# Gated delta attention with a ternary feed-forward on 8 cores: v's turn ahead of the 128-token level, a convolution tap behind the 16-token masks, output norms and spread behind the inverse's products, and POOL's weight remainder in four parts

## Chip, cores and metric

One Trainium2 chip. The same program runs on all 8 cores, each on 2 of the 16 sequences. The metric is device time in microseconds (us) of the slowest core. Engines: PE (TensorE; PEld is its weight load), DVE (VectorE), ACT (ScalarE), POOL (GpSimd), SP (SyncE, which issues the transfers).

## What is computed

For x of 16 sequences, 256 tokens, 256 channels, with xn the layer norm of x, the result is x + attention(xn) + ffn(xn). All is float32.

```python
q, k, v = (silu(short_conv4(xn @ W)) for W in (Wq, Wk, Wv))     # 16 heads of 128
g    = exp(-softplus(xn @ Wfa @ Wfb + dt_bias) * exp(A_log))    # decay per key channel
beta = sigmoid(xn @ Wb)
q, k = l2norm(q) * 128 ** -0.5, l2norm(k)
# per head, per token t:
S = S * g[t][:, None]
S = S + k[t][:, None] * ((v[t] - k[t] @ S) * beta[t])[None]
o[t] = q[t] @ S
out = (rmsnorm(o) * norm_w * sigmoid(xn @ Wga @ Wgb)) @ Wo
# ffn: silu(xn @ ternary(W_up)) * (xn @ ternary(W_gate)) @ ternary(W_down)
```

## The kernel before

Each core holds 512 tokens (2 sequences of 2 chunks of 128) and walks over the 16 heads. The recurrence is not run token by token. Inside each 256-token sequence the decayed products of keys with keys and of queries with keys are built by levels of h = 1, 2, 4, 8, 16, 32, 64 and 128 tokens: at each level PE multiplies the later half of each 2h block with the earlier half (`level`, `level64`, `level128`), DVE scales `KQ` by the decay `G` for the next level (`up` on DVE, semaphores `kq2` to `kq128`), POOL scales `KL` and halves `G` (`up` on POOL, `kl2` to `kl128`), and DVE masks the products into `L` and `AQc` (`masks`, `ev1` to `ev32`). A level's matmuls wait for both `kq` and `kl` of that level. A triangular inverse T is then built by the same doubling (PE `inv_m` and `inv_t`, ACT copies `M`, DVE updates `Tm` and transposes it to `Tt`), and solved against v (`solve_0`, `solve_x`, `solve_1`), which gives the output of a head (`output`).

The heads are a software pipeline. A step has the units a (its levels 2 to 128), b (the head before a: inverse, solve, output), c (the head after a: projections, convolutions, its level 1), d (two before a: output norm), and e (two after a: its weights, and the gate projection `proj_g`). The order on each engine is written out by hand in its own `step`; engines meet only at semaphores. Nothing is reordered at run time, so an instruction that waits holds all behind it on its engine. a, b, c, d and e all exist in the steps 2 to 13. The ternary feed-forward fills step 0. In step 15 and behind it there are no projections left.

Names and places that matter below:
- PE `v_turn` (line 418): four transposes of `vv` (v after the convolution) into bank `bG`, read by ACT's `v_norm`.
- PE `level128` (line 454): needs `kq128` (DVE line 1148, 128x256) and `kl128` (POOL line 1465, 128x128).
- PE `out_norms` (line 556) sums `osq` over channels, which POOL adds up at line 1475 (`os_ok`); `spread` (line 563) spreads the result over partitions, from POOL's `rr` (line 1496).
- Projections run in three passes on high and low parts of the weights: `whi` (ACT line 941, a copy of `wraw`) and `wlo` = `wraw` - `whi` (POOL line 1502, `split`, semaphore `wh_lo`). `wraw` has 7 blocks of 128 columns: one for the gate, two each for k, q and v. `W_F, W_K, W_Q, W_V = 0, 1, 3, 5` are their first blocks. SP loads the next head's `wraw` behind `wh_lo` of the one before.
- DVE's convolution taps are `conv(c, n, j)` (line 1112). `inv_t` on DVE is lines 1195 and 1198, and 1200 and 1202 at h = 32.

Of the kernel before, what the change touches and what calls it, by code (L numbers as in the profile page):

```python
# [7 lines left out]
F32 = mybir.dt.float32  # L8
F32R = mybir.dt.float32r
U32 = mybir.dt.uint32  # L10
ALU = mybir.AluOpType
# [3 lines left out]
P = 128  # L15
# [6 lines left out]
KT = HID // P  # L22
# [66 lines left out]
def build(nc, x_d, wh_d, wgb_d, sm_d, wfg_d, wb_d, wo_d, nw_d, wup_d, wgt_d, wdn_d, const_d, out_d):  # L89

    ctx = ExitStack()
    with ctx:  # L92
# [44 lines left out]
        def free_slots(h0, n):  # L137
# [59 lines left out]
        S = {}  # L197
# [15 lines left out]
                      "og_ok"],  # L213
            "POOL": ["wh_lo", "g_sum", "os_ok", "kl2", "kl4", "kl8", "kl16", "kl32", "kl64", "kl128", "nh_ok",
                     "mb0", "mb1", "mb2", "wo_ok", "rr_ok"],
# [149 lines left out]
        def _(pe):  # L365
# [9 lines left out]
            def proj_g(u, p):  # L375

                now(pe, u, "wh_lo")
                before(pe, u, "g_read")
                older(pe, u, "v_norm")
                three(bG, W_F, fh[:, :], fl[:, :], p, True, True).then_inc(S["proj_g"], 1)  # L380

            def proj(u, n, t, p):

                bnk, w0 = {"k": (bX, W_K), "q": (bY, W_Q), "v": (bfirst_v if u.h == 0 else bX, W_V)}[n]
                if t == 0:
                    if n == "v":
                        if u.h > 0:
                            now(pe, u, "cv3_k")
                    else:
                        before(pe, u, {"k": "cv3_v", "q": "ev0"}[n])  # L390
                last = three(bnk, w0 + t, xh[:, t, :], xl[:, t, :], p, t == 0, t == KT - 1)
                if t == KT - 1:
                    last.then_inc(S[f"proj_{n}"], 1)
# [173 lines left out]
            def step(a, b, c, d, e, p):  # L567
# [12 lines left out]
                for h in LEVELS[1:]:  # L580
                    if b:
                        inv_m(b, 1 - p, h)
                    if h == 2:
                        dense(fill[h][0])
                        level_outputs(a.h, "before lv2")
                    level(a, h)
                    if d and h == 2:
                        out_norms(d)
                    if h > 2:
                        dense(fill[h][0])  # L590
                    if d and h == 4:
                        spread(d)
                    spare(a.h, h)
                    level_outputs(a.h, f"m{h}")
                    if b:
                        inv_t(b, h)
                    dense(fill[h][1])
                    level_outputs(a.h, f"t{h}")
# [4 lines left out]
                if b:  # L603
                    inv_t64(b)
                if a:
                    level128(a)
                spare(a.h, 64)
                if b:
                    solve_0(b, 1 - p)
                v_turn(a, b, c)  # L610
                if c:
# [489 lines left out]
        def _(ve):  # L1101
# [126 lines left out]
            def step(a, b, c, d, e, p):  # L1228
# [11 lines left out]
                for h in LEVELS[1:]:  # L1240
                    up(a, h)
                    if h == 2 and d:
                        out_norms(d)
                    if c:
                        between(fill[h][0])
                    if b:
                        inv_t(b, h)
                    masks(a, p, h)
                    spare(a.h, h)
                    if h == 4 and d:  # L1250
# [192 lines left out]
        def _(gp):  # L1443
# [53 lines left out]

            def split(u, p):

                now(gp, u, "wh_hi")  # L1500
                older(gp, u, "proj_v")
                GT(wlo[p][:, :], wraw[:, :], whi[p][:, :].bitcast(F32), ALU.subtract).then_inc(S["wh_lo"], 1)  # L1502

            def step(a, b, c, d, e, p):
# [19 lines left out]
                if e:  # L1524
                    split(e, p)
                if c and a.h == 0:
# [3 lines left out]
                if c:  # L1530
                    up(c, 1)
                    scaled_masks(c, 0)
                if b:
                    out_squares(b, 1 - p)
# [92 lines left out]
```

## Time and profile before

| | us |
|---|---|
| median of 3 runs, slowest core | 530.42 (529.62 to 530.58) |
| profiled execution, its own time | 532.74 |
| span of its slowest core (core 4) | 531.0 |
| spans of all 8 cores | 521.0 to 531.0 |
| PE busy, core 4 | 467.6 (88%) |
| DVE busy, core 4 | 407.1 (77%) |
| ACT and POOL busy, core 4 | 336.4 (63%) and 324.2 (61%) |

The span runs from the first to the last instruction of the slowest core. Busy shares are means over a feed-forward stage, the twelve full steps and an end without projections. The granted clock of TensorE has two levels, 1.00 (2.4 GHz) and 0.50 (1.2 GHz), and is averaged over a stretch.

### The profile page before, as it was taken

To read this page: it belongs to the slowest core of one execution; us is meant where nothing else is said; L and a number is where in the kernel's file an instruction comes from. 1 tells how busy PE (TensorE), PEld (TensorE's weight loads), DVE (VectorE), ACT (ScalarE), POOL (GpSimd) and SP (SyncE) were. 2 spreads that over 40 slices of the span, in tenths; PEclk is the share of its full clock that TensorE was granted. 3 is DMA by queue.
4 is the path that set the end of the run, shared out by engine and by line. 5 is a ranking of instruction groups with operands and counts; after the bars stand their busy time and mean duration, and the time that the engine had idled before them with its cause. 6 is when DMAs were issued, how large, how long until landed. Compare 5 with 4: busy or idle time off the path is not lost. (4 is left out here: it accounts for less than half of the span.)

```text
span 531.0 us, 22546 instructions; the slowest of 8 cores (521.0 to 531.0 us)
## 1 busy us (share of the span) xinstructions
PE 467.6 (88%) x9298; PEld 359.3 (68%) x9298; DVE 407.1 (77%) x921; ACT 336.4 (63%) x701; POOL 324.2 (61%) x422
## 2 busy tenths in 40 slices
PE   1867688899999999999999999999999999999995
PEld 1556576676767676767676767677767676777674
DVE  5997776969898989798989897979797989754212
ACT  2455484667777777677777776767677776614120
POOL 2046584758686868586868685858586868461101
PEclk9978789979999999899999998989899999999996
DMA  8910001010101010101010101010101000000001
GB/s 243 314 41 2 1 1 36 9 36 6 40 7 38 9 37 9 37 9 37 9 38 7 38 9 38 8 37 8 38 5 41 3 8 9 2 4 6 2 2 41
DMA packets 6437, 16.83 MB, mean 32 GB/s; under 512 B 960, under 2 KB 3136, under 8 KB 5824
## 3 DMA queue, kind: packets, MB, share of 16 engines
q1 hardware_dynamic: 6336, 15.39, 9.1%
q8 instruction: 75, 1.23, 0.9%
q14 instruction: 26, 0.21, 0.1%
HBM read 14.86 MB, written 0.52 MB: 29 GB/s over the span
## 5 line engine op out<-in xcount | busy, mean ns | idle before, releaser
L1457 POOL TENSOR_TENSOR G<-G 128x256 f32<-128x256 f32 (+2 forms) x96 | 66.8, 695 | 73.0 <-PE bank L437 47.7
L1112 DVE SCALAR_TENSOR_TENSOR acc<-bank,smalls,acc 128x510 f32<-128x510 f32 x144 | 106.4, 739 | 4.7 <-ACT acc L802 3.4
L1148 DVE TENSOR_TENSOR KQ<-KQ,G 128x512 f32<-128x512 f32 (+1 forms) x112 | 83.9, 749 | 17.3 <-PE bank L446 11.1
L1465 POOL TENSOR_TENSOR KL<-KL,G 128x256 f32<-128x256 f32 x96 | 70.5, 734 | 4.7 <-PE bank L446 4.6
L870 ACT ACTIVATE M<-bank 128x256 f32<-128x256 f32 x80 | 30.3, 379 | 54.1 <-PE bank L468 47.4
L437 PE MATMUL bank<-KQ,KL 128*64 128x64 f32 x1280 | 55.3, 229 | 2.8 <-POOL KL L1465 1.7
L1475 POOL TENSOR_TENSOR osq<-osq,qsq 128x512 f32<-128x512 f32 x16 | 20.5, 1283 | 59.0 <-ACT osq L935 59.0
L1488 POOL TENSOR_TENSOR mb<-cst,b2n 128x128 f32<-128x128 f32 x96 | 42.8, 465 | 21.3 <-DVE b2n L1135 21.3
L437 PEld LDWEIGHTS bank<-KQ,KL 128*64 128x64 f32 x1280 | 44.4, 138 | 12.8 <-issue 10.2
L371 PE MATMUL bank<-xh,whi 128*128 128x512 f32 x96 | 48.0, 500 | 2.4 <-DVE acc L1112 1.4
L802 ACT ACTIVATE acc<-bank,smalls 128x512 f32<-128x512 f32 x48 | 33.0, 687 | 25.4 <-PE bank L373 25.0
L922 ACT ACTIVATE U<-bank,b 128x128 f32<-128x128 f32 x64 | 20.0, 364 | 37.6 <-PE bank L527 21.2
L468 PEld LDWEIGHTS bank<-Tm,L 32*32 32x32 f32 x2048 | 22.6, 106 | 24.2 <-issue 22.4
L372 PE MATMUL bank<-xl,whi 128*128 128x512 f32 x96 | 38.4, 400 | 0.0
L1502 POOL TENSOR_TENSOR wlo<-wraw,whi 128x896 fp32r<-128x896 f32 x16 | 33.7, 2104 | 7.8 <-ACT whi L941 7.8
L373 PE MATMUL bank<-xh,wlo 128*128 128x512 f32 x96 | 38.3, 399 | 0.0
L709 PE MATMUL bank<-wo,OG 128*128 128x256 f32 x128 | 36.7, 413 | 0.8 <-DVE OG L1226 0.8
L1195 DVE TENSOR_TENSOR Tm<-bank,Tm 128x128 f32<-128x128 f32 x64 | 18.2, 285 | 21.4 <-PE bank L486 21.4
L1470 POOL TENSOR_TENSOR gbuf<-gbuf,grel 128x512 f32<-128x512 f32 x16 | 26.7, 1667 | 12.1 <-ACT gbuf L818 12.1
L468 PE MATMUL bank<-Tm,L 32*32 32x32 f32 x2048 | 29.6, 194 | 3.0 <-DVE Tm L1195 3.0
L1168 DVE COPY_PREDICATED AQc<-cst,bank 128x128 f32<-128x128 uint32 x96 | 32.1, 334 | 0.0
L486 PE MATMUL bank<-M,Tt 32*32 32x32 f32 x2048 | 29.6, 193 | 2.5 <-issue 0.7
(159 smaller groups left out, 1215.4 us busy)
## 6 DMA issues: line engine op xcount, KB each, us to landing
wraw<-wh_dram SPq DMA_DIRECT2D x16, 448.0 KB, 3.3
wo<-wo_dram SPq DMA_DIRECT2D x1, 2048.0 KB, 19.8
slots<-wup_dram SPq DMA_DIRECT2D x1, 1024.0 KB, 9.5
slots<-wgt_dram SPq DMA_DIRECT2D x1, 1024.0 KB, 12.8
slots<-wdn_dram SPq DMA_DIRECT2D x1, 1024.0 KB, 15.1
wgb<-wgb_dram SPq DMA_DIRECT2D x16, 64.0 KB, 1.8
xt<-x_dram SPq DMA_DIRECT2D x1, 512.0 KB, 3.7
out_dram<-xt SPq DMA_DIRECT2D x2, 256.0 KB, 2.0
```

The costliest lines, as they stand in the source:

```text
L371: mm(bnk[:, :], whi[p][:, cols], hi, start=first, stop=False)
L372: mm(bnk[:, :], whi[p][:, cols], lo, start=False, stop=False)
L373: return mm(bnk[:, :], wlo[p][:, cols], hi, start=False, stop=last)
L437: last = mm(bnk[rows, c * H:(c + 1) * H].rearrange("p (k n h) -> p k n h", k=2, h=h), left[:, t0:t0 + H], right, start=True, stop=True)
L468: last = mm(bM[rows, c * H + block.start:c * H + block.stop], L[p][rows, LEVELS.index(h), c, block], Tm[rows, c, block], start=True, stop= ...
L709: last = mm(out_cols(out_bank, c), OG[:, u.h, c * P:(c + 1) * P], wo[:, u.h, :], start=(u.h == 0 and c % 2 == 0), stop=(u.h == HEADS - 1 a ...
L1112: STT(a, s, smalls[:, u.h, c0 + 3 - j:c0 + 4 - j], a, ALU.mult, ALU.add).then_inc(S[f"cv{j}_{n}"], 1)
L1148: TT2(o, o, g, ALU.mult).then_inc(S[f"kq{2 * h}"], 1)
L1457: GT(G[2 * h][:, :].unsqueeze(2), g2[:, :, 0, :], g2[:, :, 1, :], ALU.mult)
L1465: GT(o, s, g, ALU.mult).then_inc(S[f"kl{2 * h}"], 1)
L1488: last = GT(mb[:, n, :, :], const(K_SM + SB * n, SB).unsqueeze(1).to_broadcast([P, NC, SB]), b2n[:, :].unsqueeze(2).to_broadcast([P, NC, S ...
L1502: GT(wlo[p][:, :], wraw[:, :], whi[p][:, :].bitcast(F32), ALU.subtract).then_inc(S["wh_lo"], 1)
```

## The change

1. PE: `v_turn` moves from behind `solve_0` to the place ahead of `level128`.
2. PE: `out_norms` (step h = 2) and `spread` (h = 4) move from behind that level's products to behind `inv_t` of the same h. DVE's `out_norms` follows its `inv_t` too.
3. DVE: at h = 16 the tap q2 moves from ahead of `inv_t` and `masks` to behind both.
4. POOL: the one subtraction of 896 columns becomes four (gate 128, keys 256, queries 256, values 256). The first two stay ahead of `up(a, 64)`; the last two move behind `up(c, 1)` and the masks for c. A new semaphore `wf_lo` says that the gate's part is there, and `proj_g` waits for it; the key projection now waits for `wh_lo`, which follows the last part.

```diff
             def proj_g(u, p):
 
-                now(pe, u, "wh_lo")
+                now(pe, u, "wf_lo")
...
                 if t == 0:
+                    if n == "k":
+                        now(pe, u, "wh_lo")
...
                     level(a, h)
-                    if d and h == 2:
-                        out_norms(d)
                     if h > 2:
                         dense(fill[h][0])
-                    if d and h == 4:
-                        spread(d)
                     spare(a.h, h)
                     level_outputs(a.h, f"m{h}")
                     if b:
                         inv_t(b, h)
+                    if d and h == 2:
+                        out_norms(d)
+                    if d and h == 4:
+                        spread(d)
                     dense(fill[h][1])
...
                 if b:
                     inv_t64(b)
+                v_turn(a, b, c)
                 if a:
                     level128(a)
                 spare(a.h, 64)
                 if b:
                     solve_0(b, 1 - p)
-                v_turn(a, b, c)
...
                     up(a, h)
-                    if h == 2 and d:
-                        out_norms(d)
-                    if c:
+                    if c and h < 16:
                         between(fill[h][0])
                     if b:
                         inv_t(b, h)
+                    if h == 2 and d:
+                        out_norms(d)
                     masks(a, p, h)
+                    if c and h == 16:
+                        between(fill[h][0])
...
-            def split(u, p):
+            def split_part(p, w0, w1):
+
+                cols = slice(w0 * P, w1 * P)
+                return GT(wlo[p][:, cols], wraw[:, cols], whi[p][:, cols].bitcast(F32), ALU.subtract)
+
+            def split_gate(u, p):
 
                 now(gp, u, "wh_hi")
                 older(gp, u, "proj_v")
-                GT(wlo[p][:, :], wraw[:, :], whi[p][:, :].bitcast(F32), ALU.subtract).then_inc(S["wh_lo"], 1)
+                split_part(p, W_F, W_K).then_inc(S["wf_lo"], 1)
...
                 if e:
-                    split(e, p)
+                    split_gate(e, p)
+                    split_keys(p)
                 if c and a.h == 0:
                     gate_sum(c)
                 up(a, 64)
@@
                     up(c, 1)
                     scaled_masks(c, 0)
+                if e:
+                    split_queries(p)
+                    split_values(e, p)
```

PE, around the 128-token level of a full step, before: `inv_t64` (`Tt,M`), the level (`KQ,KL`), `solve_0` (`Vn,Tx`), `v_turn` (`cst,vv`), key norms.

```order
L504 MATMUL bank<-Tt,M 64x64 x4
L454 MATMUL bank<-KQ,KL 128x256 x2
L512 MATMUL bank<-Vn,Tx 128x128 x2
L418 MATMUL bank<-cst,vv 128x128 x4
L400 MATMUL bank<-cst,ksq 32x4 x16
```

The same place of the changed kernel:

```order
L506 MATMUL bank<-Tt,M 64x64 x4
L420 MATMUL bank<-cst,vv 128x128 x4
L456 MATMUL bank<-KQ,KL 128x256 x2
L514 MATMUL bank<-Vn,Tx 128x128 x2
L402 MATMUL bank<-cst,ksq 32x4 x16
```

The transposes have moved ahead of the level and of `solve_0`; nothing else there has moved.

DVE, at h = 16 of a full step, before: `up` (128x32x16), the tap q2 (254), `inv_t` (`Tm`, `Tt`), the masks (`L`, `AQc`), the tap q3 (253), `up` for the next level.

```order
L1148 TENSOR_TENSOR KQ<-KQ,G 128x32x16
L1112 SCALAR_TENSOR_TENSOR acc<-bank,smalls,acc 128x2x254
L1195 TENSOR_TENSOR Tm<-bank,Tm 128x8x16
L1198 STREAM_TRANSPOSE Tt<-Tm 128x256
L1164 TENSOR_TENSOR L<-bank,mb 128x8x16
L1168 COPY_PREDICATED AQc<-cst,bank 128x8x16
L1112 SCALAR_TENSOR_TENSOR acc<-bank,smalls,acc 128x2x253
L1148 TENSOR_TENSOR KQ<-KQ,G 128x16x32
```

The same place of the changed kernel:

```order
L1150 TENSOR_TENSOR KQ<-KQ,G 128x32x16
L1197 TENSOR_TENSOR Tm<-bank,Tm 128x8x16
L1200 STREAM_TRANSPOSE Tt<-Tm 128x256
L1166 TENSOR_TENSOR L<-bank,mb 128x8x16
L1170 COPY_PREDICATED AQc<-cst,bank 128x8x16
L1114 SCALAR_TENSOR_TENSOR acc<-bank,smalls,acc 128x2x254
L1114 SCALAR_TENSOR_TENSOR acc<-bank,smalls,acc 128x2x253
L1150 TENSOR_TENSOR KQ<-KQ,G 128x16x32
```

The tap q2 now stands beside q3; the update of `Tm` follows `up` directly.

POOL, from the 32-token scaling of a full step to the sum of squares, before: `KL` for 64 tokens, the subtraction `wlo`, `KL` for 128 tokens, then c's `G` and `KL`, c's masks `mb`, and `osq`.

```order
L1465 TENSOR_TENSOR KL<-KL,G 128x8x32
L1502 TENSOR_TENSOR wlo<-wraw,whi 128x896
L1465 TENSOR_TENSOR KL<-KL,G 128x2x64
L1457 TENSOR_TENSOR G<-G 128x256
L1465 TENSOR_TENSOR KL<-kq,G 128x256
L1488 TENSOR_TENSOR mb<-cst,b2n 128x128 x2
L1475 TENSOR_TENSOR osq<-osq,qsq 128x512
```

The same place of the changed kernel:

```order
L1469 TENSOR_TENSOR KL<-KL,G 128x8x32
L1505 TENSOR_TENSOR wlo<-wraw,whi 128x128
L1505 TENSOR_TENSOR wlo<-wraw,whi 128x256
L1469 TENSOR_TENSOR KL<-KL,G 128x2x64
L1461 TENSOR_TENSOR G<-G 128x256
L1469 TENSOR_TENSOR KL<-kq,G 128x256
L1492 TENSOR_TENSOR mb<-cst,b2n 128x128 x2
L1505 TENSOR_TENSOR wlo<-wraw,whi 128x256 x2
L1479 TENSOR_TENSOR osq<-osq,qsq 128x512
```

384 of the 896 columns are left ahead of `KL` for 128 tokens, and 512 stand between `mb` and `osq`.

## Rows read from the trace of the kernel before

**Rows 1.** Cores: span and mean granted TensorE clock, cores 4 and 5.

```profile
core 4: 531.0 us, clock 0.953
core 5: 521.0 us, clock 0.983
```

**Rows 2.** Timeline, core 4, PE, 286 to 304: start, duration, instructions, [idle before <-releaser].

```profile
289.14 0.44 PE L464 MATMUL bank<-Tm,L 32*32 32x32 f32 x16 [0.29 <-DVE Tm L1195]
...
292.72 0.67 PE L504 MATMUL bank<-Tt,M 64*64 64x64 f32 x8
294.25 1.10 PE L454 MATMUL bank<-KQ,KL 128*128 128x256 f32 x4 [0.86 <-DVE KQ L1148]
...
295.63 0.60 PE L418 MATMUL bank<-cst,vv 128*128 128x128 f32 x4
296.16 0.43 PE L400 MATMUL bank<-cst,ksq 128*32 128x4 f32 x32
...
301.75 0.50 PE L371 MATMUL bank<-xh,whi 128*128 128x512 f32 x1
...
303.49 0.43 PE L556 MATMUL bank<-cst,osq 128*32 128x4 f32 x32 [0.16 <-POOL osq L1475]
```

**Rows 3.** Timeline, core 4, PE, the next step's `spread` and the products behind it.

```profile
306.94 1.05 PE L563 MATMUL bank<-cst,rr 128*128 128x128 f32 x8
307.92 0.45 PE L486 MATMUL bank<-M,Tt 32*32 32x32 f32 x32
```

**Rows 4.** Timeline, core 4, DVE, the same two steps.

```profile
288.05 0.74 DVE L1112 SCALAR_TENSOR_TENSOR acc<-bank,smalls,acc 128x508 f32<-128x508 f32 x1
...
292.83 1.06 DVE L1148 TENSOR_TENSOR KQ<-KQ,G 128x256 f32<-128x256 f32 x1 [0.28 <-PE bank L446]
...
297.89 0.42 DVE L1209 TENSOR_TENSOR R<-Vn,bank 128x256 f32<-128x256 f32 x1 [0.39 <-PE bank L519]
...
308.45 0.29 DVE L1195 TENSOR_TENSOR Tm<-bank,Tm 128x128 f32<-128x128 f32 x1 [0.48 <-PE bank L486]
```

**Rows 5.** Timeline, core 4, POOL, the same two steps.

```profile
290.45 1.12 POOL L1465 TENSOR_TENSOR KL<-KL,G 128x256 f32<-128x256 f32 x1
291.53 2.08 POOL L1502 TENSOR_TENSOR wlo<-wraw,whi 128x896 fp32r<-128x896 f32 x1
293.57 0.58 POOL L1465 TENSOR_TENSOR KL<-KL,G 128x128 f32<-128x128 f32 x1
...
298.94 1.14 POOL L1488 TENSOR_TENSOR mb<-cst,b2n 128x128 f32<-128x128 f32 x2 [0.95 <-DVE b2n L1135]
302.14 1.29 POOL L1475 TENSOR_TENSOR osq<-osq,qsq 128x512 f32<-128x512 f32 x1 [2.06 <-ACT osq L935]
...
307.43 0.67 POOL L1465 TENSOR_TENSOR KL<-KL,G 128x256 f32<-128x256 f32 x1
```

**Rows 6.** Timeline, core 4, ACT, the copy of M for 32 tokens.

```profile
289.66 0.36 ACT L870 ACTIVATE M<-bank 128x256 f32<-128x256 f32 x1
```

**Rows 7.** Timeline, core 5, all engines, step 14, which has no e.

```profile
445.87 0.68 PE L504 MATMUL bank<-Tt,M 64*64 64x64 f32 x8
...
445.99 0.42 DVE L1148 TENSOR_TENSOR KQ<-KQ,G 128x256 f32<-128x256 f32 x1 [0.29 <-PE bank L446]
...
446.03 0.64 POOL L1465 TENSOR_TENSOR KL<-KL,G 128x128 f32<-128x128 f32 x1 [1.31 <-PE bank L446]
...
446.78 1.10 PE L454 MATMUL bank<-KQ,KL 128*128 128x256 f32 x4 [0.23 <-issue]
```

**Rows 8.** Timeline, core 4, PE, the 128-token level of the next two steps.

```profile
320.17 1.57 PE L454 MATMUL bank<-KQ,KL 128*128 128x256 f32 x4 [0.87 <-DVE KQ L1148]
347.60 1.70 PE L454 MATMUL bank<-KQ,KL 128*128 128x256 f32 x4 [0.86 <-DVE KQ L1148]
```

**Rows 9.** Windows, core 4: stretch, length, busy of PE, PEld, DVE, ACT, POOL, PEclk, DMA.

```profile
321.00:324.00 3.00, 3.00 (x44) 2.47 (x45) 2.09 (x3) 1.37 (x5) 2.04 (x2) 0.50 0.31 112
```

**Rows 10.** The page's DMA issues: KB each, us to landing.

```profile
wraw<-wh_dram SPq DMA_DIRECT2D x16, 448.0 KB, 3.3
```

More of the change, by code:

```diff
@@ L213, in build @@
                       "og_ok"],
-            "POOL": ["wh_lo", "g_sum", "os_ok", "kl2", "kl4", "kl8", "kl16", "kl32", "kl64", "kl128", "nh_ok",
+            "POOL": ["wf_lo", "wh_lo", "g_sum", "os_ok", "kl2", "kl4", "kl8", "kl16", "kl32", "kl64", "kl128", "nh_ok",
                      "mb0", "mb1", "mb2", "wo_ok", "rr_ok"],
@@ L1496, in scales, with split_keys, split_queries, split_values @@
                 GT(rr[:, :], st[:, :], const(K_NHALF, NC), ALU.pow).then_inc(S["rr_ok"], 1)
-            def split(u, p):
+            def split_part(p, w0, w1):
+                cols = slice(w0 * P, w1 * P)
+                return GT(wlo[p][:, cols], wraw[:, cols], whi[p][:, cols].bitcast(F32), ALU.subtract)
+            def split_gate(u, p):
                 now(gp, u, "wh_hi")
                 older(gp, u, "proj_v")
-                GT(wlo[p][:, :], wraw[:, :], whi[p][:, :].bitcast(F32), ALU.subtract).then_inc(S["wh_lo"], 1)
+                split_part(p, W_F, W_K).then_inc(S["wf_lo"], 1)
+            def split_keys(p):
+                split_part(p, W_K, W_Q)
+            def split_queries(p):
+                split_part(p, W_Q, W_V)
+            def split_values(u, p):
+                split_part(p, W_V, W_V + KT).then_inc(S["wh_lo"], 1)
+            def split(u, p):
+                split_gate(u, p)
+                split_keys(p)
+                split_queries(p)
+                split_values(u, p)
             def step(a, b, c, d, e, p):
@@ L1524, in step @@
                 if e:
-                    split(e, p)
+                    split_gate(e, p)
+                    split_keys(p)
                 if c and a.h == 0:
@@ L1532, in step @@
                     scaled_masks(c, 0)
+                if e:
+                    split_queries(p)
+                    split_values(e, p)
                 if b:
```

## The prediction, on record before the changed kernel ran

> **What bounds the kernel now.** I read the list of cores first. The slowest core is 10 us longer than core 5, and its mean granted clock is 0.953 against 0.983 [rows 1]. So the time has two parts: what the program takes, and what falls of the clock add on the unluckiest core. Then the page's head: PE is the busiest engine (88% in the table above), and in the full steps it is nearly always at work. So I read PE's timeline of one full step for the places where it waits. The level's start at 294.25 and the next one's at 320.17 give a step of 25.92 us [rows 2, 8]. The large wait stands in each full step ahead of the 128-token level: 0.86 us, put down to DVE's `KQ` [rows 2]. DVE's `KQ` ends at 292.83 + 1.06 = 293.89, though, and POOL's `KL` at 293.57 + 0.58 = 294.15; PE starts at 294.25. The last releaser is POOL, and `KL` comes so late because it stands behind the subtraction `wlo` of 2.08 us, which ends at 293.61 [rows 4, 5]. Smaller waits are 0.16 for `osq` ahead of `out_norms` and 0.29 for DVE's `Tm` ahead of the 32-token product [rows 2]. DVE in turn sat 0.48 us waiting for the T product of h = 4, which stands behind `spread` on PE [rows 3, 4].
>
> **The cost of a fall of the clock.** The step from 320.17 to 347.60 is 27.43 us, 1.51 more than the quiet one before it. In it the windows show 0.50 (1.2 GHz) for 321 to 324, and the level's own matmuls took 1.57 instead of 1.10 [rows 2, 8, 9]. What PE did just before was to wait 0.87 us; the next such level, slow as well at 1.70, had waited 0.86. So the clock falls where PE has waited ahead of the level, on some cores and in some steps: the 10 us between cores 4 and 5 would be some 6 such falls, those of the feed-forward and of the end with them (an estimate).
>
> **Part 4 with part 1, around the level.** Step 14 has no e and so no subtraction: there `KQ` takes 0.42 instead of 1.06, `KL` ends at 446.03 + 0.64 = 446.67, which is 0.80 behind the start of `inv_t64`, and the level starts 0.91 behind it [rows 7]. In a full step it starts 294.25 - 292.72 = 1.53 behind it [rows 2]. In the changed kernel 384 of 896 columns stay in front: 2.08 x 384/896 = 0.89, so they end at 291.53 + 0.89 = 292.42, ahead of the 64-token products that `KL` waits for anyway (`KQ` was released by them at 292.83). Between `inv_t64` and the level now stand the transposes, whose stride is 296.16 - 295.63 = 0.53 [rows 2]. `inv_t64`'s own stride is at least its 0.67 less some overlap, about 0.60, so the level starts 1.13 behind it, when `KQ` and `KL` have been there for 0.2 us. That is 1.53 - 1.13 = **0.40 us a step**. If nothing but the filling came of it (`KL` as late as now), this term would be 0.
>
> **Part 1, behind the level.** `v_turn` no longer stands between `solve_0` and the key norms: 0.53 less on PE. But what follows hangs on DVE: it idled 0.39 ahead of `R` waiting for `solve_x` [rows 4], and PE needs `R` for `solve_1`. So the gain lies between 0.39 and 0.53; I take **0.45**. ACT's `v_norm` stays where it is, and ACT only reads the turned v later than it is made.
>
> **Parts 2 and 3, from the step's start to `inv_t64`.** The wait of 0.16 ahead of `out_norms` goes, since 0.4 us of T products now stand in front. `spread` behind the T product of h = 4 gives that product to DVE up to its stride, 307.92 - 306.94 = 0.98, sooner; DVE had idled 0.48 for it, so it gains 0.48 at most plus the 0.16 [rows 2, 3, 4]. q2 behind the masks makes `Tm` ready up to 0.74 sooner, more than the 0.29 that PE waited. DVE is full between these places, so moving q2 shifts no end there. `out_norms` 0.4 us later on DVE and PE is covered: POOL's `rr` comes behind a mask pair of its own. Bounds: at least 0.16, at most 0.16 + 0.29 + 0.48 = 0.93. The upper end isn't reached: ACT's copy of M for h = 32 [rows 6] ends at 290.02 behind a queue (decay, table load, v's silu) that begins with POOL's gate sum, and these are only as much earlier as the level-8 products are. PE will now wait there instead, some 0.3 us ahead of the 32-token T product. I take **0.45**, the middle.
>
> **Part 4, what moves back.** The last 512 columns cost 2.08 x 512/896 = 1.19 by their share. Cut in pieces they cost more by what an instruction costs beside its columns, between 0 and the 0.49 that `KL` gives (0.58 for 128 columns, 0.67 for 256). Nearest are the subtraction and `osq`: 2.08 for 896 and 1.29 for 512 give 0.26 per 128 columns and 0.24 a piece. So the two last pieces take 4 x 0.26 + 2 x 0.24 = 1.53, and the two first 3 x 0.26 + 2 x 0.24 = 1.27 instead of 0.89, ending at 292.80, still ahead of what `KL` waits for. `mb` ends at 298.94 + 1.14 = 300.08, 0.45 sooner now: 299.63, and `wh_lo` comes at 299.63 + 1.53 = 301.16. PE wants it for the key projection at 301.75 - 0.45 = 301.30 [rows 2, 5]. So it is hidden by 0.14 us; POOL had sat 2.06 idle there before `osq` [rows 5], which needs no more than it has. Without the cover each us is a us of PE. SP's load of the next `wraw` waits for `wh_lo`, is issued about 301.16 - 293.61 = 7.5 us later than now, and lands in 3.3 [rows 10]. ACT's copy of it stands behind a table load, the k tap, two copies of M and two gate passes of the next step, so I price it at 0; if it were late, each us would hold ACT. SP's small load for the second gate is queued behind it and wanted a step later.
>
> What it runs beside decides its price. POOL's `KL` took 1.12 beside DVE's `KQ`, and 0.67 elsewhere; `osq` took 1.29 for 512 columns beside DVE work that reads PSUM [rows 5]; DVE's `KQ` took 1.06 beside the subtraction and 0.42 without it [rows 4, 7]. The moved parts lie beside taps v2 and v3, which read a PSUM bank and one SBUF tile, so I take no slowing.
> The Trainium skill (GPSIMD Engine Reference, Specifications) says that POOL's SBUF interfaces are shared with VectorE and that instructions with two SBUF inputs contend. The 0.42 against 1.06 agrees. By it the parts would be slowed only where `KQ` of c reaches into them, a few tenths at most, which the 0.14 may not hold.
>
> **The sum.** 0.40 + 0.45 + 0.45 = 1.30 a full step. Twelve full steps (2 to 13) give 15.6. Step 1 has no d (0.8). Step 14 has no subtraction to lose: 0.45 + 0.45 - (1.13 - 0.91) = 0.7. Step 0 has a wait to fill, but the moved parts then hold up its key projection, 0; the end, 0. In all 17.1. The profiled execution took 532.74 (span 531.0), and the median 530.42 is 2.3 below it. With the wait ahead of the level gone, I expect two falls fewer on the slowest core, 3.0. 532.7 - 17.1 - 3.0 = 512.6 for such an execution, and 2.3 less for the median: **510**.
> The Trainium skill (TensorE: Matmul & The Clock Gate, What's actually happening) says that the throttled state is the default and activity releases it. The fall behind a wait in this trace agrees.
>
> **Rivals.**
> A. Middle gains vanish (20%): DVE or ACT holds the step as long as before up to `inv_t64`, and only the terms around the level stay, 0.85 a step. 14 x 0.85 is 12, one fall fewer: 530.4 - 12 - 1.5 = 517. For it: DVE is nearly full there. Against it: its 0.48 wait.
> B. POOL becomes the bound (12%): the moved parts are slowed like `KL`, one of them or both (1.12 / 0.67 = 1.7). Then they take 2.1 to 2.6 instead of 1.53, `wh_lo` is 0.4 to 0.9 late, and some 0.7 a step is left: 14 x 0.7 = 10 less, 520. The small margin of 0.14 speaks for it.
> C. Slower (4%): the same place, but the two parts cost over 1.53 + 0.14 + 1.30 = 3.0 us. That is the point from which it decides. At 3.3 us each step is 0.3 longer, 534. Against it: no POOL row here is slowed by more than 1.7.
> D. No effect (3%): `KL` still ends last, say because the 384 columns cost 0.4 more than taken and `KL` 1.12, and the key projection takes back what `v_turn` gives: 530.
> E. The clock stops falling in mid-run altogether (8%): 6 falls, 9 us instead of 3: 504.
> The forecast itself has 53%, its own range 505 to 515.
>
> **Range and chances.** Down to E and up to B: 503 to 520 leaves out part of B, C and D. About 0.2% (1 us) is what a measurement can tell. Faster: 0.92; same 0.03; slower 0.05.
>
> **What would show it.** A full step of about 24.6 us; no wait, or under 0.2, ahead of the 128-token level, with `KQ` at about 0.42; no wait ahead of `out_norms`; a new wait of some 0.3 for ACT's M ahead of the 32-token T product; the first key projection not waiting for POOL's `wlo`; POOL's four pieces together at about 2.8 us. It is wrong if that projection waits, if `inv_t64` comes no sooner within the step, or if the falls of the clock move to another wait.

## The result and the profile after

The changed kernel takes 508.30 us (median of 4 runs, 507.09 to 508.85) against 530.02 for the kernel before in the same comparison (529.33 to 530.58). The ratio is 0.9588 [0.9565, 0.9610], 21.7 us less. 510 was predicted. Some executions of a kernel run in a slower state, with the cores of one die at a lower granted clock; the ratios and intervals below leave these out, the medians do not.

The head of the page of the changed kernel, its slices of PE's clock, and one group of its section 5:

```profile
span 506.7 us, 22609 instructions; the slowest of 8 cores (502.3 to 506.7 us)
...
PEclk9978799899999999999999999999999999999996
...
L439 PE MATMUL bank<-KQ,KL 128*64 128x64 f32 x1280 | 56.0, 230 | 12.2 <-POOL KL L1469 11.1
```

The same line of clock slices for the kernel before:

```profile
PEclk9978789979999999899999998989899999999996
```

The 8s in mid-run are gone. Counted in stretches of 4 us from 100 to 480 us, on all 8 cores of one execution, TensorE's clock fell 17 times before (5 of them on core 4, 5 on core 7) and 0 times after. And the page has a new large wait: PE idles 11.1 us in all for POOL's `KL` ahead of `level` (line 439).

Cores of the changed kernel, span and mean granted clock:

```profile
core 1: 506.7 us, clock 0.967
core 2: 502.3 us, clock 0.986
```

One full step on PE, core 1, timeline (start, duration, instructions, [idle before <-releaser]), from the 32-token level to `spread` in the next step. It answers to [rows 2, 3].

```profile
277.77 0.69 PE L439 MATMUL bank<-KQ,KL 128*64 128x64 f32 x16 [0.88 <-POOL KL L1469]
...
280.97 0.65 PE L506 MATMUL bank<-Tt,M 64*64 64x64 f32 x8
281.55 0.66 PE L420 MATMUL bank<-cst,vv 128*128 128x128 f32 x4
282.04 1.03 PE L456 MATMUL bank<-KQ,KL 128*128 128x256 f32 x4
...
288.65 0.45 PE L470 MATMUL bank<-Tm,L 32*32 32x32 f32 x32
...
290.93 0.44 PE L558 MATMUL bank<-cst,osq 128*32 128x4 f32 x32
...
294.47 1.16 PE L565 MATMUL bank<-cst,rr 128*128 128x128 f32 x8
```

No wait is left ahead of the 128-token level, which starts 282.04 - 280.97 = 1.07 behind `inv_t64`, nor ahead of `out_norms` (line 558) or `spread` (565). The new wait, 0.88, stands ahead of the 32-token level.

Its releaser, POOL of the same core (it answers to [rows 5]):

```profile
275.27 1.47 POOL L1485 TENSOR_TENSOR nh<-ssk,cst 128x4 f32<-128x4 f32 x1
...
276.89 0.62 POOL L1469 TENSOR_TENSOR KL<-KL,G 128x256 f32<-128x256 f32 x1
...
279.79 1.14 POOL L1505 TENSOR_TENSOR wlo<-wraw,whi 128x128 fp32r<-128x128 f32 x2
...
286.23 1.14 POOL L1492 TENSOR_TENSOR mb<-cst,b2n 128x128 f32<-128x128 f32 x2 [0.52 <-DVE b2n L1137]
287.34 1.41 POOL L1505 TENSOR_TENSOR wlo<-wraw,whi 128x256 fp32r<-128x256 f32 x2
```

`KL` for 32 tokens ends at 276.89 + 0.62 = 277.51 behind `nh`, the power of the key norms, which takes 1.47 for 4 columns. The level starts at 277.77, 0.26 behind that end. The four parts of `wlo` take 1.14 + 1.41 = 2.55.

DVE of the same core, around the 128-token level and behind the 4-token one (to [rows 4]):

```profile
280.97 0.42 DVE L1150 TENSOR_TENSOR KQ<-KQ,G 128x256 f32<-128x256 f32 x1 [0.32 <-PE bank L448]
...
285.18 0.42 DVE L1211 TENSOR_TENSOR R<-Vn,bank 128x256 f32<-128x256 f32 x1
...
294.94 0.28 DVE L1197 TENSOR_TENSOR Tm<-bank,Tm 128x128 f32<-128x128 f32 x1
...
295.99 0.68 DVE L1228 TENSOR_TENSOR OG<-OGr,bank 128x512 f32<-128x512 f32 x1
...
297.36 0.69 DVE L1150 TENSOR_TENSOR KQ<-KQ,G 128x512 f32<-128x512 f32 x1
...
301.53 1.51 DVE L1114 SCALAR_TENSOR_TENSOR acc<-bank,smalls,acc 128x508 f32<-128x508 f32 x2
303.18 0.69 DVE L1150 TENSOR_TENSOR KQ<-KQ,G 128x512 f32<-128x512 f32 x1
303.91 0.28 DVE L1202 COPY Tm<-bank 32x128 f32<-32x128 f32 x1
```

PE's 64-token product of the inverse, `inv_m64`, follows that last row:

```profile
304.34 0.68 PE L497 MATMUL bank<-Tm,LT 64*64 64x64 f32 x8
```

`KQ` takes 0.42 now, and neither `R` nor `Tm` at h = 4 waits for PE any more. Behind the row at 293.01 no DVE row shows a wait up to the 64-token level. `inv_m64` starts 0.15 behind the end of DVE's copy of `Tm` (303.91 + 0.28 = 304.19), so DVE is what releases it. But DVE had a short gap too: the taps end at 301.53 + 1.51 = 303.04, and `KQ` starts 0.14 later, 0.03 behind the end of that step's 32-token level (302.46 + 0.69 = 303.15), which had waited 0.83 for POOL's `KL`. `KQ` may not be scaled before the level has read it. This chain, `KL`, level, `KQ`, `Tm`, matters below.

**Where the time came from.** A quiet step of before (core 5) and of after (core 1, from the level at 282.04 to that at 306.73), cut at the same three marks. The marks of before:

```profile
134.72 1.10 PE L454 MATMUL bank<-KQ,KL 128*128 128x256 f32 x4 [0.86 <-DVE KQ L1148]
...
141.83 0.45 PE L468 MATMUL bank<-Tm,L 32*32 32x32 f32 x32
...
159.10 0.67 PE L504 MATMUL bank<-Tt,M 64*64 64x64 f32 x8
160.64 1.10 PE L454 MATMUL bank<-KQ,KL 128*128 128x256 f32 x4 [0.86 <-DVE KQ L1148]
```

| stretch | before | after | gain | predicted |
|---|---|---|---|---|
| `inv_t64` to the 128-token level | 1.54 | 1.07 | 0.47 | 0.40 |
| level to the next step's first `inv_m` product | 7.11 | 6.61 | 0.50 | 0.45 |
| that product to the next `inv_t64` | 17.27 | 17.01 | 0.26 | 0.45 |
| step | 25.92 | 24.69 | 1.23 | 1.30 |

Over whole executions, the fastest core was at 518.0 before and at 500.7 after, in any run: 17.3 is near what the program gained, though it sets the fastest of 16 executions against the fastest of 4. The slowest core's mean span went from 527.3 to 506.3, 21.0. The difference, about 4 us, is what I put down to the falls of the clock (an estimate). Between cores 1 and 2 of the changed kernel 4.4 us are left. About 1.1 lies ahead of the first 128-token level, 1.0 in the steps, and 2.4 behind the last level, where the clock of core 1 is down; windows of core 1 (stretch, length, busy of PE, PEld, DVE, ACT, POOL, PEclk, DMA share, GB/s):

```profile
100.00:480.00 380.00, 363.14 (x8352) 278.29 (x8352) 316.84 (x768) 281.23 (x592) 278.50 (x397) 1.00 0.07 20
480.00:507.00 27.00, 20.68 (x198) 15.32 (x196) 4.92 (x11) 3.82 (x10) 2.28 (x2) 0.82 0.06 21
```

### The profile page after: what moved, and what is told of

Its sections match the earlier page's. It is cut to its first block and busy times, and to the rows that moved or that the text cites. A ratio compares the mean times of both kernels' runs of the same rounds, so it can differ in the third digit from the quotient of the medians.

```text
span 506.7 us, 22609 instructions; the slowest of 8 cores (502.3 to 506.7 us)
## 1 busy us (share of the span) xinstructions
PE 456.4 (90%) x9298; PEld 351.4 (69%) x9298; DVE 399.2 (79%) x921; ACT 337.3 (67%) x701; POOL 334.0 (66%) x470
## 3 DMA queue, kind: packets, MB, share of 16 engines
q8 instruction: 75, 1.23, 1.0%
## 5 line engine op out<-in xcount | busy, mean ns | idle before, releaser
L1461 POOL TENSOR_TENSOR G<-G 128x256 f32<-128x256 f32 (+2 forms) x96 | 74.8, 779 | 65.3 <-PE bank L439 41.3
L1150 DVE TENSOR_TENSOR KQ<-KQ,G 128x512 f32<-128x512 f32 (+1 forms) x112 | 75.1, 670 | 19.6 <-PE bank L448 9.8
L1469 POOL TENSOR_TENSOR KL<-KL,G 128x256 f32<-128x256 f32 x96 | 63.8, 665 | 8.4 <-PE bank L448 7.7
L439 PE MATMUL bank<-KQ,KL 128*64 128x64 f32 x1280 | 56.0, 230 | 12.2 <-POOL KL L1469 11.1
L804 ACT ACTIVATE acc<-bank,smalls 128x512 f32<-128x512 f32 x48 | 33.0, 687 | 25.1 <-PE bank L373 24.6
L1505 POOL TENSOR_TENSOR wlo<-wraw,whi 128x128 fp32r<-128x128 f32 (+1 forms) x64 | 42.9, 691 | 7.5 <-ACT whi L943 7.5
L488 PEld LDWEIGHTS bank<-M,Tt 32*32 32x32 f32 x2048 | 23.1, 107 | 13.9 <-issue 11.8
L1200 DVE STREAM_TRANSPOSE Tt<-Tm 128x256 f32<-128x256 f32 x64 | 28.5, 445 | 2.2
```

Of the source, the lines that this page charges most:

```text
L439: last = mm(bnk[rows, c * H:(c + 1) * H].rearrange("p (k n h) -> p k n h", k=2, h=h), left[:, t0:t0 + H], right, start=True, stop=True)
L488: last = mm(bT[rows, c * H + block.start:c * H + block.stop], Tt[rows, c, block], M[rows, c, block], start=True, stop=True)
L1150: TT2(o, o, g, ALU.mult).then_inc(S[f"kq{2 * h}"], 1)
L1461: GT(G[2 * h][:, :].unsqueeze(2), g2[:, :, 0, :], g2[:, :, 1, :], ALU.mult)
L1469: GT(o, s, g, ALU.mult).then_inc(S[f"kl{2 * h}"], 1)
L1505: return GT(wlo[p][:, cols], wraw[:, cols], whi[p][:, cols].bitcast(F32), ALU.subtract)
```

## The experiments

The main theory was that of the prediction: three separate gains, each from one part, and falls of the clock that follow the wait ahead of the 128-token level. The rivals were that the gain is the falls alone (the wait filled, whatever fills it), and that one part carries it all. "Quiet step" below is the distance of two 128-token levels of a core without a fall between them, at the value that comes back most; 25.92 before, 24.69 after. Other full steps without a fall are some tenths longer: their mean is 25.94 before and 24.78 after. Falls are counted as above, over 8 cores of one execution, so a difference of a few between two kernels says little.

### Part 1 alone: v's turn ahead of the level

```diff
                 if b:
                     inv_t64(b)
+                v_turn(a, b, c)
                 if a:
                     level128(a)
                 spare(a.h, 64)
                 if b:
                     solve_0(b, 1 - p)
-                v_turn(a, b, c)
```

> The kernel before with v's turn ahead of the 128-token level, and nothing else. Theory (my terms add): the level starts no sooner, since POOL's KL still ends last, and PE gains 0.45 a step behind it, 14 x 0.45 = 6; the wait ahead of the level shrinks from 0.86 to about 0.35, and if the falls of the clock hang on it, they go too, 4 more: 518 to 521. Rival 1: the falls do not hang on that wait: 524. Rival 2: what PE gains behind the level is lost at R or at the next step's osq: 528 to 530.

517.91 us, ratio 0.9811 [0.9769, 0.9853]; quiet step 25.48, 0.44 less; 0 falls. PE, core 2:

```profile
259.61 0.68 PE L504 MATMUL bank<-Tt,M 64*64 64x64 f32 x8
260.22 0.66 PE L418 MATMUL bank<-cst,vv 128*128 128x128 f32 x4
261.16 1.10 PE L454 MATMUL bank<-KQ,KL 128*128 128x256 f32 x4 [0.28 <-issue]
```

The level still starts 261.16 - 259.61 = 1.55 behind `inv_t64`, as before: the transposes fill the wait and don't shorten it, since POOL's `KL` is as late. The 0.44 comes behind the level. So this part's price of 0.45 a step holds, 13 x 0.44 = 5.7 in all, and the rest of the 11.5 us in this comparison (529.43 before) goes with the falls, 17 of which became 0 in the profiled execution. That the rest is their price is an inference, and no run here separates it.

### Part 4 alone: POOL's four parts

```diff
-                    split(e, p)
+                    split_gate(e, p)
+                    split_keys(p)
...
                     scaled_masks(c, 0)
+                if e:
+                    split_queries(p)
+                    split_values(e, p)
```

> The kernel before with POOL's remainder in four parts, and nothing else. Theory: the level starts 0.91 instead of 1.53 us behind the 64-token inverse product, KQ takes 0.42, so 0.6 a step, 14 x 0.6 = 8: 521 to 522 (less, if falls go too). In step 1 the key projection waits for wlo, as in the changed kernel. Rival: POOL's moved parts delay osq or the key projection, and the gain is under 3: 527 to 530.

518.25 us, 0.9818 [0.9773, 0.9863]; quiet step 25.28, 0.64 less (mean of the full steps 25.39); 0 falls. The 521 to 522 of the theory left out what goes with the falls. PE, core 1:

```profile
308.01 0.68 PE L506 MATMUL bank<-Tt,M 64*64 64x64 f32 x8
308.91 1.10 PE L456 MATMUL bank<-KQ,KL 128*128 128x256 f32 x4 [0.23 <-issue]
```

The level starts 0.90 behind `inv_t64`, as in step 14 before [rows 7]. Parts 1 and 4 together give less than their sum at this place, because the transposes (a stride of 282.04 - 281.55 = 0.49) then stand where the wait was: 1.07 is left.

### Parts 2 and 3 alone: the orders in the middle of the step

```diff
                     if b:
                         inv_t(b, h)
+                    if d and h == 2:
+                        out_norms(d)
+                    if d and h == 4:
+                        spread(d)
...
-                    if c:
+                    if c and h < 16:
                         between(fill[h][0])
...
                     masks(a, p, h)
+                    if c and h == 16:
+                        between(fill[h][0])
```

> The kernel before with the norms and the spread behind the T products, and the tap q2 behind the 16-token masks, and nothing else. Theory: 0.45 a step up to the 64-token inverse product, 13 x 0.45 = 6: 524. Rival: all of it runs into another wait (POOL's KL for 32 tokens, ACT's M), and nothing comes of it: 528 to 530. The PE wait ahead of the 32-token products tells which: over 0.3 us for POOL's KL if the rival is right.

529.32 us, 1.0016 [0.9966, 1.0066]: no difference. This missed. The quiet step did become shorter, 25.67 (0.25 less), but core 4 shows two large waits in it now, and the clock fell some 26 times instead of 17:

```profile
256.91 0.69 PE L437 MATMUL bank<-KQ,KL 128*64 128x64 f32 x16 [0.87 <-POOL KL L1467]
...
261.65 1.10 PE L454 MATMUL bank<-KQ,KL 128*128 128x256 f32 x4 [0.90 <-DVE KQ L1148]
```

Window of core 7, 100 to 480 us (columns as above):

```profile
100.00:480.00 380.00, 353.60 (x7961) 270.10 (x7957) 317.69 (x748) 273.00 (x569) 268.21 (x355) 0.97 0.07 20
```

On the slowest core the step's gain was paid back, and more falls in the profiled execution are the likely reason: the median core was 3.1 us shorter than before (520.65 against 523.75), the slowest 0.7 us longer (528.0 against 527.3).

### The wait filled, nothing moved

Four more transposes ahead of the level, whose result is overwritten by `v_turn` at its old place.

```diff
+            def turn_early(u, b, c):
...
+                for k in range(NC):
+                    nc.tensor.transpose(bG[:, k * P:(k + 1) * P], vv[:, k * P:(k + 1) * P], const(K_ID, P))
...
                     inv_t64(b)
+                turn_early(a, b, c)
                 if a:
                     level128(a)
```

> The kernel before with the four transposes of v done twice: once ahead of the 128-token level, into the wait there, and once where they were. The result is the same, and no work leaves the path: the quiet step stays at 25.92 us. Theory (the falls of the clock hang on the idle time ahead of the level): falls in mid-run go, the slowest core is near the quiet ones, 522 to 525, and no core loses clock between 100 and 480. Rival (they come from elsewhere): 530, with as many falls as before (17 on 8 cores in the profiled execution).

528.72 us, 0.9977 [0.9935, 1.0018]; quiet step 25.93, unchanged, though PE did 0.5 us more work in it. PE, core 1:

```profile
262.23 0.66 PE L429 MATMUL bank<-cst,vv 128*128 128x128 f32 x4
263.17 1.10 PE L464 MATMUL bank<-KQ,KL 128*128 128x256 f32 x4 [0.28 <-issue]
```

In the profiled execution there was no fall on any core, and all spans lay within 518.4 to 521.5. Over all runs it was less clean: the median core gained 2.5 us (521.25 against 523.75), the slowest 1.9 (525.4 against 527.3). The filling took most falls away in some executions and not in others, and the 522 to 525 expected for the median was missed. The granted clock, averaged over all cores of the executions behind these ratios, was 0.976 before, 0.983 here, 0.984 with part 1 alone and 0.974 with parts 2 and 3, so the filling does act on the clock in the other executions too. By itself it is a small part of the 21.7 us: 1.9 on the slowest core, and the interval of the ratio includes 1.

### The changed kernel with part 2 undone

```diff
                     level(a, h)
+                    if d and h == 2:
+                        out_norms(d)
                     if h > 2:
                         dense(fill[h][0])
+                    if d and h == 4:
+                        spread(d)
...
                         inv_t(b, h)
-                    if d and h == 2:
-                        out_norms(d)
-                    if d and h == 4:
-                        spread(d)
```

> The changed kernel with the output norms and the spread back behind their level's products, ahead of the T products. Theory: these two are all of the 0.25 that parts 2 and 3 gave alone: step 24.9 to 25.0, 511 to 512. Rival: they are hidden as well, 508.

514.89 us, 0.9728 [0.9667, 0.9789]; quiet step 25.10, 0.41 more than after, where I had expected 0.25, and a median 3 us over the 511 to 512 expected; 1 fall. DVE, core 5, waits behind `spread` again as in [rows 4], and has no gap from there on:

```profile
251.62 0.29 DVE L1197 TENSOR_TENSOR Tm<-bank,Tm 128x128 f32<-128x128 f32 x1 [0.49 <-PE bank L488]
...
258.20 1.51 DVE L1114 SCALAR_TENSOR_TENSOR acc<-bank,smalls,acc 128x508 f32<-128x508 f32 x2
259.63 0.68 DVE L1150 TENSOR_TENSOR KQ<-KQ,G 128x512 f32<-128x512 f32 x1
```

The two taps, side by side by part 3, hold DVE for 259.63 - 258.20 = 1.43. In the kernel before each has another row behind it and takes about 0.65, 1.29 for both; the second of them on core 5:

```profile
261.52 0.73 DVE L1112 SCALAR_TENSOR_TENSOR acc<-bank,smalls,acc 128x506 f32<-128x506 f32 x1
262.16 0.68 DVE L1148 TENSOR_TENSOR KQ<-KQ,G 128x512 f32<-128x512 f32 x1
```

From the update of `Tm` at h = 4 to the copy of `Tm` at h = 32, DVE takes 8.72 here and 8.59 before, without a gap in either. So part 3 costs DVE 0.13 where DVE is full, which is why the step grew by more than 0.25.

### The changed kernel with part 3 undone

```diff
-                    if c and h < 16:
+                    if c:
                         between(fill[h][0])
...
-                    if c and h == 16:
-                        between(fill[h][0])
```

> The changed kernel with the tap q2 back ahead of the 16-token inverse update on DVE. Theory: what Tm gains by the move lies inside the wait for POOL's KL ahead of the 32-token level, so the step stays 24.7 and the median 508. Rival (my prediction's term): PE waits 0.29 for Tm again, and the step is 25.0: 512.

507.62 us, 0.9584 [0.9506, 0.9662]; quiet step 24.69, unchanged. PE, core 1:

```profile
253.34 0.44 PE L466 MATMUL bank<-Tm,L 32*32 32x32 f32 x16 [0.30 <-DVE Tm L1197]
254.25 0.69 PE L439 MATMUL bank<-KQ,KL 128*64 128x64 f32 x16 [0.47 <-POOL KL L1467]
```

The move of the tap is worth nothing in the changed kernel: with it one wait of 0.88, without it 0.30 + 0.47 for two. DVE is done with its taps 0.13 sooner without the move, but `KQ` starts 0.03 behind PE's 32-token level in both, so DVE only waits longer there (0.27 instead of 0.14).

### POOL's power behind the 16-token scaling

The new wait of 0.88 hangs on `nh` ahead of `up(a, 16)` on POOL, so the two changed places.

```diff
-                norms(a)
                 up(a, 16)
+                norms(a)
```

> The changed kernel with POOL's root of the key norms (1.47 us, the one power in the middle of the step) behind the scaling for level 16 instead of ahead of it. In the changed kernel PE waits 0.88 us a step there, ahead of the 32-token level, for POOL's KL. Theory (ACT's M for h = 32 ends only 0.1 us before PE reads it, so that is the next bound): the wait moves from the level to the T product behind it, the step loses 0.1 at most, 24.6, and the median stays within 2 us of 508. Rival (POOL alone holds the step): up to 0.8 a step goes, 13 x 0.8 = 10: 498.

506.21 us, 0.9564 [0.9514, 0.9614]; quiet step 24.69, unchanged; 0 falls. `KL` is in time now, and the wait stands one place on, for ACT's M ahead of the T product. PE and DVE, core 2:

```profile
253.27 1.00 DVE L1150 TENSOR_TENSOR KQ<-KQ,G 128x512 f32<-128x512 f32 x1
253.39 0.18 PE L484 MATMUL bank<-M,Tt 32*32 32x32 f32 x1 [0.83 <-issue]
```

DVE's `KQ` starts straight behind the taps now, 0.24 sooner after the last 128-token level (20.90 against 21.14 behind it). But it takes 1.00 instead of 0.69, since POOL, no longer late, scales `KL` beside it (253.10 to 253.72). It ends 0.07 later, and `inv_m64` with it. So relieving POOL's `KL` gained nothing: what DVE got back it lost beside POOL. The median is the lowest of all, but its interval overlaps that of the changed kernel.

### Step 0 with all four parts ahead

```diff
                     split_keys(p)
+                    if a.h == 0:
+                        split_queries(p)
+                        split_values(e, p)
...
-                if e:
+                if e and a.h > 0:
                     split_queries(p)
```

> The changed kernel with all four pieces of the remainder ahead of the 64-token scaling in step 0 alone. There the key projection of step 1 waits 1.64 us for wlo, and on three cores the clock falls behind it. Theory: this wait goes, 1.0 to 1.6 us less, and some falls near 90 us with it: median 506 to 507. Rival: DVE's taps of v hold the same projection (it waited 1.09 for them before the change), and only 0.3 is left: 508.

507.05 us, 0.9579 [0.9527, 0.9630]. In the changed kernel the key projection of step 1 waits for `wlo`. PE, core 2, and its window around that wait:

```profile
88.87 0.50 PE L371 MATMUL bank<-xh,whi 128*128 128x512 f32 x1 [1.64 <-POOL wlo L1505]
```

```profile
88.00:96.00 8.00, 7.13 (x140) 5.07 (x140) 6.62 (x19) 3.84 (x7) 4.96 (x10) 0.79 0.18 59
```

Here, core 4, where the clock stays up over 88 to 96:

```profile
89.35 0.47 PE L371 MATMUL bank<-xh,whi 128*128 128x512 f32 x1 [1.18 <-DVE acc L1114]
```

The wait for POOL is gone and one of 1.18 for DVE takes its place. Step 1 takes at most 25.42 on seven of the 8 cores; in the changed kernel it was 25.22 to 26.32. In the changed kernel the clock was down at 88 to 96 us on cores 0, 1 and 2, here on none. The median moved by 1.2 us, inside the intervals.

### Three attempts on the 0.88, on POOL and ACT

The first has the step-0 edit, the gate sum ahead of `up(a, 8)`, and the power behind `up(a, 16)`. The second adds ACT's silu of v behind its copy of M for 32 tokens. The third adds the silu of q behind that for 64.

```diff
-                up(a, 8)
                 if c and a.h > 0:
                     gate_sum(c)
+                up(a, 8)
...
-                silu(a, "v")
                 spare(a.h, 16)
                 if b:
                     inv_m(b, 32)
+                silu(a, "v")
...
                     inv_m64(b)
+                    if c:
+                        silu(c, "q")
```

> The changed kernel with three moves on POOL: the gate sum ahead of the scaling for level 8 (into 1.56 us in which POOL sat idle), the power behind that for level 16, and the remainder whole in step 0. Theory: what sets the step now is ACT's queue from the gate sum over the decay, the table load and v's silu to the copy of M for h = 32; the decay had waited 0.43 us for the gate sum, so the step loses 0.4: 24.3, and with 1 us of step 1 the median is 501 to 503. Rival: ACT's copy of M for h = 16, which stands ahead of the decay, holds it: 24.6 and 506.

> The same, and on ACT v's silu (0.63 us) behind the copy of M for h = 32 instead of ahead of it. Theory: M is ready as much sooner, up to the 0.9 us that PE waits in all at this place: step 23.9 to 24.0, median 496 to 498. Rival: the copy of M for 64 tokens, behind the same queue, takes most of it back ahead of the 64-token inverse product: 24.2 to 24.3, no better than the POOL moves alone, 501.

> The same, and q's silu of the next head behind the copy of M for 64 tokens. Theory: the queue ahead of that copy is 0.6 us shorter, and the rest of the wait goes: 23.8, 494 to 497. Rival: the copies into Tx behind it (ahead of solve_0) or DVE's first scaling, which reads q, wait for it: no gain over the run before, or a loss.

All three missed: 509.01, 0.9600 [0.9570, 0.9631], quiet step 24.6, 3 falls; 511.50, 0.9653 [0.9597, 0.9708], 24.6, 4 falls; 517.49, 0.9755 [0.9720, 0.9790], 25.1, 4 falls. The mean of the full steps of the first two, 24.74 and 24.77, is that of the changed kernel, 24.78. In the first, 0.33 of the wait stayed at the T product (PE, core 7):

```profile
276.21 0.18 PE L484 MATMUL bank<-M,Tt 32*32 32x32 f32 x1 [0.33 <-issue]
```

In the second it had moved on to the 64-token `inv_m`, whole again (PE, core 0):

```profile
278.21 0.65 PE L497 MATMUL bank<-Tm,LT 64*64 64x64 f32 x8 [0.90 <-DVE Tm L1202]
```

And DVE of that core is what it waits for: the scaling and, straight behind it, the copy of `Tm`:

```profile
276.75 1.00 DVE L1150 TENSOR_TENSOR KQ<-KQ,G 128x512 f32<-128x512 f32 x1
277.78 0.28 DVE L1202 COPY Tm<-bank 32x128 f32<-32x128 f32 x1
```

`inv_m64` starts 0.15 behind that copy, as in the changed kernel, where no wait shows there. The step is the same whether PE waits for POOL, for ACT or for DVE: the wait shows at the first place where someone is late, and the product is released by DVE's `Tm` each time. In all of these `KQ` runs beside POOL and takes about 1.00. Whether an attempt that keeps it at 0.69 would shorten the step was not run.

### DVE's output scaling behind the 64-token masks

If DVE's queue holds the stretch, it should help to take `OG` (0.68) out of it. The kernel has the power and step-0 edits too.

```diff
-                    if h == 4 and d:
-                        scale_out(d)
...
                 masks64(a, p)
+                if d:
+                    scale_out(d)
```

> The changed kernel with POOL's power behind level 16 and the remainder whole in step 0 (both as tried), and DVE's final scaling of an output (0.68 us) moved from behind the 4-token masks to behind the 64-token masks, where DVE sits idle 0.34 us for ACT. Theory (since the wait of 0.85 on PE only changed its place when POOL or ACT was relieved, DVE's queue from the k tap to the 32-token masks holds the step: it has no gap there): the queue is 0.6 shorter, 0.3 of it comes back behind, the step is 24.3 to 24.4, and with 1.5 less in step 1 the median is 500 to 502. Rival (the queue of PE and ACT behind the norms' tap holds the step): 24.7, 505 to 507.

514.84 us, 0.9719 [0.9673, 0.9766]; quiet step 25.03, 0.34 longer; 1 fall. Missed. DVE, core 5:

```profile
273.96 0.69 DVE L1150 TENSOR_TENSOR KQ<-KQ,G 128x512 f32<-128x512 f32 x1 [0.85 <-PE bank L439]
```

DVE reaches the scaling behind the 8-token level 0.85 early and waits for PE's products there. So ahead of that place `OG` was free, and the stretch from the first `inv_m` to `inv_t64` stays at 17.01. The 0.34 comes elsewhere: from the 128-token level to that product it is 6.95 instead of 6.61, and PE waits 0.25 for DVE's `R` (262.09, core 5), which now stands behind `OG` in DVE's queue. So this run shows what a row costs ahead of `R`, and does not test whether DVE holds the stretch before `inv_t64`. For that speak only the rows: no gap on DVE from the 8-token scaling on but the 0.14 ahead of `KQ`, and a `Tm` that releases `inv_m64`. The taps in it (0.73 and 1.51 at 299.03 and 301.53 in the changed kernel) are what would have to move; that wasn't tried.

## Why the prediction was right, and where it was not

- **What bounds it, and the releaser.** Right. The 0.86 that the trace put down to DVE's `KQ` was POOL's `KL`: with the transposes alone the level came no sooner (1.55), with POOL's parts alone it came 0.64 sooner.
- **Parts 4 and 1 at the level.** 0.40 a step predicted, 0.47 measured. The inverse's and the transposes' strides were 0.58 and 0.49, where I took 0.60 and 0.53. `KQ` at 0.42 without the subtraction beside it: as in step 14, which had shown it before the change.
- **Behind the level.** 0.45 predicted, 0.50 measured, 0.44 with that part alone.
- **The middle.** This is the step that failed: "I take 0.45, the middle" of 0.16 to 0.93. The marks show 0.26. The move of `out_norms` and `spread` is worth 0.41 in the step (0.39 of it here: 17.40 against 17.01 between the marks), as I had counted it from DVE's 0.48; the move of q2 is worth 0 at best (24.69 with and without). The working had said itself that DVE is full there and moving q2 shifts no end, and still let PE's 0.29 wait for `Tm` into the bound. It also missed a cost: without part 2 the stretch is 17.40, over the 17.27 of before, because the two taps side by side hold a full DVE for 1.43 instead of 1.29. The 0.39 of part 2 counts from there; from the kernel before, the two parts together give 0.26. With part 2 in place the cost of part 3 doesn't show, since DVE then waits for the level ahead of `KQ` anyway.
- **The new wait.** It was foreseen at 0.3, for ACT's M ahead of the 32-token T product. It came at 0.88, for POOL's `KL` ahead of the level before. ACT's M was next in line: it ended at 278.29 (277.92 + 0.37), and with POOL's power moved PE waited 0.83 for it. I had looked along ACT's queue only and not at POOL's, where the sum of the gates and a power of 1.47 stand ahead of that `KL`. It is this `KL` that delays DVE's last `KQ` by 0.14.
- **POOL's parts.** 2.8 predicted, 2.55 measured. The key projection doesn't wait for `wlo` in a full step, so neither rival B nor C had its place. It does wait in step 1, by 1.64, which I had foreseen for the moved parts and priced at 0 net.
- **Steps 1 and 14.** Step 1: 0.8 predicted; the three lowest cores had 25.78, 26.15 and 26.26 before and have 25.22, 25.23 and 25.31 now, and on the cores 0, 1 and 2, where the clock falls behind the wait of 1.64, they are at 26.27, 26.17 and 26.32, no better than the lowest of before. Step 14: 0.7 predicted, 25.28 became 24.68.
- **Sum.** 17.1 predicted. The quietest cores gave 17.1 in the profiled executions (519.4 with core 5's one fall in mid-run taken off, to 502.3) and 17.3 over all runs. That it agrees so closely is luck. The steps gave less: for the full ones 14.8 by quiet steps (12 x 1.23) and 14.4 between these two cores, against 15.6, with errors both ways (-0.19 a step in the middle, +0.12 around the level), about 0.6 for step 14, and 0.3 for step 15, priced at 0. Step 1 gained nothing on core 2. And 2.06 of the 17.1 lies ahead of the first 128-token level (it starts at 82.64 on core 5 before, at 80.58 on core 2 after), where nothing was booked and where the cores of the changed kernel alone differ by 4.5.
- **The clock.** Two falls fewer, 3.0 us, against about 4 measured on the slowest core. In the profiled execution the mechanism of rival E is what happened: no fall at all in mid-run. Its time (504) did not, since 4.4 us of difference between cores were left, most of it in the feed-forward and the end, where the clock is down in both kernels. The forecast was 1.7 us too high, of which about 1 is this term.

**What lets the clock fall** is only half told by the runs. A wait of 0.86 to 0.90 ahead of the 128-token level went with 17 and 26 falls. With the same place filled, or the wait there shortened, and nothing else moved, there were 0 in the profiled executions. But the changed kernel without part 2 has no such wait and had 1. And a wait just as long ahead of the 32-token level (0.88, in the changed kernel) or at its T product (0.83) went with 0, and one of 0.90 at the 64-token `inv_m` with 4. So length alone does not decide, and where the difference lies stays open. That the falls follow from the wait ahead of the 128-token level is a correlation over few executions, not shown as a cause.

## What to carry to other kernels

When a wait names one engine, compare the ends of all that the instruction needs: the last to end is the releaser, and its queue, not its own duration, is where the time is. A wait of an engine that isn't late at its next meeting point is slack: relieving its releaser moves it on. An engine that is no longer late also starts to run beside others: here DVE's `KQ` won 0.24 and lost 0.31 beside POOL. Before pricing an order change, ask whether the engine whose instruction is moved is full up to the place where the other waits; if it is, the gain is zero, and what the new neighbours of the row cost comes on top. And short waits of PE can go with falls of the clock that cost more than the wait (1.5 against 0.9 here), so a change that removes one wait should be looked at on the spans of all cores, not on the step alone.

## What the runs showed of the hardware

- Cutting POOL's subtraction: 128 + 256 columns took 1.14 and 256 + 256 took 1.41. That is 0.27 for 128 columns and about 0.17 for a piece beside its columns (an estimate: 1.41 = 4 x 0.27 + 2 x 0.17), and the uncut 896 columns by this, 7 x 0.27 + 0.17 = 2.06, agree with the 2.08 of [rows 5]. With the power moved, and `KQ` beside them, the first pair took 1.59.
- A power on 4 columns took POOL 1.47 in the changed kernel and 1.01 with only its place changed; the gate sum of 512 columns took 1.72 before and 1.28 after. The Trainium skill (GPSIMD Engine Reference, Specifications) says that POOL shares its SBUF interfaces with VectorE and contends with VectorE instructions that have two SBUF inputs. These durations, 1.3 to 1.5 times apart, agree with it: the longer ones lie beside DVE's `KQ`, which reads `KQ` and `G`.
- DVE's `KQ` of 512 columns for the 64-token level took 0.69 in the changed kernel and 1.00 with POOL's power moved; POOL's `G` of 8 columns took 0.70 and 0.20. Of `KQ` and what POOL does beside it, the one that started first was the short one in each (303.18 against 303.23; POOL's `KL` at 253.10, `KQ` at 253.27).
- Two taps in a row took DVE 1.43, and 1.29 with another row behind each.
- A fall of the clock cost about 1.6 us (the step of 27.43 against 25.92 shows 1.51). In the changed kernel all 8 cores show a granted clock of 1.00 over 380 us in which PE was busy 363.14 (core 1). So the upper level was held on every core of the chip at once here, with a wait of 0.88 in each step.
